# Two attention stages: batches 2 to 5 in a hardware loop instead of written out

**Profiler page.** How to read it: one execution, slowest core, us unless ns; L and a number is a source line. 1 busy time by engine, 2 the same in 40 slices (tenths; PEclk the granted TensorE clock), 3 DMA queues, 4 the chain that set the end, 5 groups by cost and what they waited for, 6 DMA issues and landing times. The chain is left out here.

```text
span 626.6 us, 14129 instructions
## 1 busy us (share of the span) xinstructions
PE 414.6 (66%) x5030; PEld 305.6 (49%) x5030; DVE 367.5 (59%) x865; ACT 257.5 (41%) x523; POOL 297.7 (48%) x565
## 2 busy tenths in 40 slices
PE   4486899889635100899993057786876995556674
PEld 3254566555425000799993024554543653334454
DVE  3254677667566700367671126776755875599883
ACT  1154666556402100566661115665644674322221
POOL 2784667664144677011112575556455412346531
PEclk9987999999955555799998558899888899578995
DMA  6889200000030111222221000000000000000000
GB/s 179 286 288 414 102 3 4 2 3 3 3 135 1 38 50 46 66 80 77 77 69 43 17 7 11 18 19 19 6 14 18 2 3 2 1 0 18 8 17 25
DMA packets 26178, 34.04 MB, mean 54 GB/s; under 512 B 3440, under 2 KB 21376, under 8 KB 25344
## 3 DMA queue, kind: packets, MB, share of 16 engines
q1 hardware_dynamic: 22976, 28.71, 13.4%
q0 software_dynamic: 2048, 4.20, 2.2%
q10 hardware_dynamic: 1088, 0.26, 0.2%
HBM read 17.65 MB, written 15.52 MB: 53 GB/s over the span
## 5 line engine op out<-in xcount | busy, mean ns | idle before, releaser
L955 DVE TENSOR_REDUCE b_nmax<-b_S 128x4 f32<-128x512 f32 x64 | 43.6, 681 | 26.2 <-PE b_S L1104 25.8
L1032 ACT ACTIVATE b_prob<-b_prob 128x512 f32<-128x512 f32 x64 | 40.5, 633 | 31.4 <-DVE b_prob L957 31.1
L1018 ACT COPY b_pT<-b_T 128x512 f32<-128x512 f32 x64 | 37.4, 584 | 35.7 <-PE b_T L1113 35.6
L1113 PE MATMUL b_T<-con,b_prob 128*128 128x128 f32 x256 | 43.2, 295 | 9.9 <-ACT b_pT L1018 9.9
L1113 PEld LDWEIGHTS b_T<-con,b_prob 128*128 128x128 f32 x256 | 30.9, 149 | 33.6 <-issue 18.9
L1572 ACT ACTIVATE e_hid<-e_H,b1T 128x256 f32<-128x256 f32 x92 | 36.1, 477 | 25.3 <-PE e_H L1642 25.3
L957 DVE TENSOR_TENSOR b_prob<-b_S,b_nmax 128x512 f32<-128x512 f32 x64 | 44.2, 691 | 2.2
L1363 POOL COPY e_w<-w 128x512 f32 x23 | 14.1, 619 | 65.6 <-PE e_Y L1653 65.6
L445 POOL COPY a_V<-a_vtok 32x128 f32<-32x128 f32 (+1 forms) x128 | 36.7, 287 | 17.9 <-ACT a_gz L631 12.7
L1653 PE MATMUL e_Y<-e_w,e_hid 128*128 128x128 f32 x368 | 44.8, 275 | 0.1
L1653 PEld LDWEIGHTS e_Y<-e_w,e_hid 128*128 128x128 f32 x368 | 42.8, 192 | 0.3 <-ACT e_hid L1572 0.3
(11 more groups left out here) (329 smaller groups left out, 1115.3 us busy)
## 6 DMA issues: line engine op xcount, KB each, us to landing
expert_rows<-w SPq DMA_DIRECT2D x4, 2048.0 KB, 15.0
e_rows_in<-expert_rows SPq DMA_DIRECT2D x23, 128.0 KB, 2.1
expert_rows<-e_y SPq DMA_DIRECT2D x23, 128.0 KB, 1.8
rows<-modulation SPq DMA_DIRECT2D x1, 2048.0 KB, 11.0
w<-in_L_ffn_W SPq DMA_DIRECT2D x1, 2048.0 KB, 16.0
gates<-modulation SPq DMA_DIRECT2D x2, 512.0 KB, 4.8
e_rows<-modulation SPq DMA_DIRECT2D x1, 1024.0 KB, 4.6
out<-x SPq DMA_DIRECT2D x8, 128.0 KB, 1.8
```

What stands on the lines that cost most here:

```text
L955: link(nc.vector.tensor_reduce(mx, s3, AX, ALU.max))
L1018: nc.scalar.copy(pT[:, u, :], bankT[:]).then_inc(s_pT, 1)
L1032: nc.scalar.activation(prob[:, k % 4, :], prob[:, k % 4, :], ACT.Exp).then_inc(s_prob, 1)
L1113: last = nc.tensor.transpose(bankT[:, P * i:P * i + P], prob[:, r, P * i:P * i + P], ident)
```

**Starting point.**

- median of 3 runs: 628.63 us (627.13 to 629.15)
- profiled execution, its own time: 628.63 us
- span of its trace: 626.6 us, 14129 instructions
- TensorE matmul / weight load busy: 414.6 us (66%) / 305.6 us (49%)
- VectorE / ScalarE / GpSimd busy: 367.5 us (59%) / 257.5 us (41%) / 297.7 us (48%)
- mean granted TensorE clock: 0.833
- second attention, first and last score matmul: 371.6 and 515.9 us
- instruction queues: 40 packets, 0.66 MB, and 26 packets, 0.21 MB

**Reference program.**

```python
h = _layernorm(x) * (1 + ca) + sa
x = x + ga * _L0_attn_ref(h, ...)   # windows of 32, 16 heads, plus attention to 64 pooled latents
h = _layernorm(x) * (1 + cb) + sb
x = x + gb * _L0_ffn_ref(h, ...)    # 8 experts, top 2
h = _layernorm(x) * (1 + ca) + sa
x = x + ga * _L1_attn_ref(h, ...)   # windows of 64, 16 heads
h = _layernorm(x) * (1 + cb) + sb
x = x + gb * _L1_ffn_ref(h, ...)    # blockwise FP4 quantised gated FFN
return x
```

**Change tried.** In both attention stages each of the four engines' programs goes through `run` instead of `spell`, and the chains of GpSimd and VectorE are told how many counts a pair of batches takes. `spell` is removed.

```diff
-def spell(eng, slots, slot, prologue, ahead=1, after=2):
-
-    prologue()
-    for b in range(-ahead, B + after):
-        for k in range(slots):
-            slot(b, k, b % 2)
...
# attention0
+            link.per_pair = 2 * 6
-            spell(pool, NU, slot, prologue)
+            run(pool, NU, slot, prologue, [link])
+            link.per_pair = 2 * (NU + 4)
-            spell(dve, NU, slot, prologue)
+            run(dve, NU, slot, prologue, [link])
-            spell(act, NU, slot, lambda: None)
+            run(act, NU, slot, lambda: None)
-            spell(pe, NU, slot, lambda: None)
+            run(pe, NU, slot, lambda: None)
...
# attention1
+            link.per_pair = 2 * 6
-            spell(pool, NU, slot, prologue)
+            run(pool, NU, slot, prologue, [link])
+            link.per_pair = 2 * (NU + 3)
-            spell(dve, NU, slot, prologue)
+            run(dve, NU, slot, prologue, [link])
-            spell(act, NU, slot, prologue)
+            run(act, NU, slot, prologue)
-            spell(pe, NU, slot, lambda: None)
+            run(pe, NU, slot, lambda: None)
```

**Forecast.** Attention was taken as bound by TensorE with the ring of waits scores, shift, exponential, transpose, copy. Register work 3 us, TensorE 3 us, jumps and entries under 1 us: +6 to +7 us on 628.6, predicted 634.5 us, 80% range 624 to 648.

**Effect.** Slower: a run takes 0.87% more time than it did.

The looped kernel takes 633.37 us (median of 6 runs, 632.33 to 636.0) against 628.4 us for the kernel before (6 runs, 627.13 to 629.27). The ratio is 1.0087, 95% interval 1.0061 to 1.0112: slower by 0.9%, 5.0 us. Measured once more beside other kernels it was 632.43 against 627.64 us, ratio 1.0076, interval 1.0057 to 1.0096.

The account below looks back on a forecast made before the run.

Parts of the forecast that it names:

- 0.4 us of register work on each of eight batches: Both attention stages, batches 2 to 5: about twice the last stage's waits, so 0.4 us per looped batch, 3 us.
- TensorE, short of issue, pays a further 0.4 us per batch: TensorE in the looped attention batches: already short of issue, a further 0.4 us per batch, 3 us, net of dropped waits.
- Loop entry and jumps under 1 us together: Both attention stages: the two jumps back and the loop entries cost under 1 us together.
- The way to the other side: Gaps before L741, mainly redundant bank waits: dropping them saves 1 us on eight batches, 621 us; faster by over 0.3%: 0.2.
- The last stage's loop as a ruler: Last stage, VectorE's L1847: 9.27 us per looped batch against 9.08 us outside, so looping costs 0.19 us per batch.

**Why the prediction was right in its total and wrong in its parts.**

**The total.** Forecast were 634.5 us with 624 to 648 us around it, and slower by over 0.3% with a chance of 0.66. Measured were 633.37 against 628.4 us, ratio 1.0087. The direction and the size came out, by a sum whose parts were wrong: about 3 us for waits on eight batches and 3 us for TensorE, where only the second stage's four batches carry the loss, most of it from VectorE and GpSimd. That 634.5 lies 1.1 us from the measured time is luck.

**The main cause.** In the second attention stage two engines on the path, VectorE and GpSimd, got register instructions behind waits on their own results. The four batches there that are now looped take 87.48 us instead of 84.12 us. With VectorE's program alone looped they take 85.61 us, with GpSimd's alone 85.60 us: 1.5 us each. With all four engines looped there, and the first stage written out, they take 86.58 us, so the two don't simply add. On VectorE the subtraction follows its maximum after 0.80 to 0.83 us instead of 0.71 to 0.73 us, because the value of its second wait is computed only once its first wait is over. With that register instruction moved ahead of the maximum, and no instruction fewer, the step is 0.72 us again, the four batches take 85.81 us, and the whole kernel is 0.21% above before instead of 0.76 to 0.87%, though measured in another set of runs. On GpSimd two such waits and the jump back come before the gather on which each batch waits, and its row numbers are ready 0.2 us later in a batch, 0.45 to 0.65 us in the one behind the jump. That these two are GpSimd's whole cost is inferred: its loop as a whole was run, its waits and its jump were not run apart.

**"0.4 us of register work on each of eight batches."** The price was carried over from the last stage's loop, 0.19 us per batch, doubled for the number of waits. On VectorE not the number of waits counts but which of them hold a register instruction behind them on the path. The second stage paid 0.84 us per batch in the mean. The first paid nothing in net: with its loop alone the kernel took 627.13 us against 628.79 us, and its four batches went from 66.35 to 64.94 us in the kernel after. VectorE's steps grew there as well, from 4.27 to 4.73 us in a batch of six, but TensorE sets the pace, busy 27 of 30 us.

**"TensorE, short of issue, pays a further 0.4 us per batch."** This step was wrong. In the second stage TensorE's loop was not run alone, but VectorE's and GpSimd's alone cost 1.5 us each, and all four engines' together 2.5 us, which leaves no room for 1.6 us of TensorE's. The prediction took a batch of the first stage for 14 us, five starts in 70 us; batches there take 15.90 to 17.14 us. One without a long pause takes 15.90 us before and 15.87 to 15.95 us after. TensorE came out ahead in one batch: written out, its stream of matmuls stops for 1.02 us in the middle of a run of products, and on the loop's second trip it doesn't. The stretch fetched 6 packets of instructions instead of 14, and the second trip none. The trace agrees as far as it goes: a pair of batches is some 1,100 matmul and weight load records there, and the batch in which TensorE jumps back takes 15.95 us, without a stall.

**"Loop entry and jumps under 1 us together."** Right in size for what can be seen; loop entry was not measured by itself. The one jump that shows on the path is GpSimd's in the second stage, a gap of 0.41 us. The gap before VectorE's first maximum behind its jump is 0.34 us against 0.33 us.

**The way to the other side: redundant bank waits behind the gaps before the latent transposes.** Those gaps were put down to "issue" and read as the price of up to five waits per bank. With the waits reduced to one, the gap stays: TensorE's matmul idles 0.62 to 0.71 us there in the looped batches where it idled 0.73 us. One such matmul before and after:

```profile
94.54 0.41 PE L741 MATMUL a_J<-con,a_OLl 128*128 128x128 f32 x2 [0.73 <-DVE a_local L540]
95.95 0.44 PE L735 MATMUL a_J<-con,a_OLl 128*128 128x128 f32 x2 [0.64 <-DVE a_local L534]
```

The prediction read the label of the weight load in front of it, "issue". The matmul itself names VectorE's `a_local` in both traces, so the trace before already spoke against the sequencer. After, the weight load names it too. "Issue" had meant that the profile named no releaser, not that the sequencer was at work. With VectorE's register instructions moved ahead of its waits the gap shrinks to 0.53 to 0.62 us, as it should if it is a wait for VectorE. The waits before, 60 to 130 us (total, times, longest):

```profile
PEld a_J L741 <- issue: 4.6, 5, 0.9
...
PE a_J L741 <- DVE a_local L540: 3.6, 5, 0.7
```

and after, 62 to 132 us:

```profile
PEld a_J L735 <- DVE a_local L534: 3.6, 4, 1.0
...
PEld a_J L735 <- issue: 0.9, 1, 0.9
```

**The last stage's loop as a ruler.** It gave 9.27 us per looped batch and 9.08 us outside. In the trace after, the same program in the same stage gives 9.32 and 8.77 us, from these lines of VectorE's timeline:

```profile
559.59 0.88 DVE L1843 TENSOR_TENSOR q_u<-q_gu,q_sg 128x704 f32<-128x704 f32 x1
...
596.88 0.87 DVE L1843 TENSOR_TENSOR q_u<-q_gu,q_sg 128x704 f32<-128x704 f32 x1
...
605.65 0.88 DVE L1843 TENSOR_TENSOR q_u<-q_gu,q_sg 128x704 f32<-128x704 f32 x1
```

The difference of 0.19 us moved to 0.55 us with no change to the stage. Nor was it a difference of loop against no loop. Of the last looped batch and the one behind it, before (stretch, length, TensorE, its weight loads, VectorE, ScalarE, GpSimd busy, granted clock, DMA share, GB/s):

```profile
584.85:592.95 8.10, 4.87 (x26) 3.55 (x26) 8.10 (x20) 2.41 (x6) 3.50 (x4) 1.00 0.06 16
592.95:602.03 9.08, 7.24 (x30) 4.70 (x30) 7.72 (x19) 2.04 (x5) 4.13 (x5) 0.81 0.05 15
```

The four looped batches take 9.68, 8.80, 10.49 and 8.10 us at granted clocks of 0.74, 1.00, 0.67 and 1.00, and the batch behind them has less work on VectorE, 7.72 us against 8.10 to 8.80 us. At full clock two looped batches are shorter than the one outside the loop. The mean of 9.27 us mixes clocks, and the two kinds of batch do not have the same work, so no price can be read from it.

**What stays open.** With either stage looped alone the kernel is 0.22% faster and 0.31% slower than before; with both it is 0.76 to 0.87% slower. The traces show 3.4 us in the second stage and 1.4 us back in the first; where the rest of the 5 us arises is not settled. Of the second stage's 3.4 us, 1.8 us lie in batch 4 alone: it takes 21.61 us before, 21.61 us with VectorE alone looped and 21.68 us with this stage alone looped, but 23.15 to 23.40 us in the three traces with both stages looped; with this stage all written out beside a looped first stage it takes 22.24 us, and with GpSimd alone looped 22.55 us. Why is not shown. The granted clock over the four batches is 0.90 in the traces before and after, so its mean does not explain the difference.

**What to carry to other kernels.**

On VectorE a loop cost where a register instruction sat behind a wait on the path, about 0.09 us each time, not where registers were computed while the engine worked. So look at each engine's instruction list for a wait that is carried by a register instruction, and have the value computed before the work that is waited for. Written out code is not free either: here every batch's code was fetched, and one pause of TensorE went away with that fetch, though a similar pause turned up behind the loop. A price read from another stage's loop has to be read at equal clock and equal work. A gap labelled "issue" is not yet a sequencer at its limit: see what the matmul behind the weight load names, and whether the gap shrinks when the instructions around it do.

**What the runs showed of the hardware that had not been expected.**

- A register instruction between a wait and the next VectorE operation adds 0.08 to 0.10 us to a step of 0.72 us (0.77 to 0.83 us, depending on the slot, where it was 0.69 to 0.73 us). Ahead of the wait it adds nothing (0.69 to 0.73 us).
- On GpSimd, a wait on its own result with a value from a register leaves a gap of 0.17 to 0.18 us where a constant leaves 0.07 to 0.09 us (from 449.95 to 450.04 us in the trace before). The jump back shows as 0.41 to 0.45 us there; on VectorE (gap of 0.34 us against 0.33 us) and TensorE (batch of 15.95 us against 15.90 us) it doesn't show.
- Written out code stopped TensorE for 1.02 us inside a run of matmuls without any wait, after the same matmul in four traces, and for 1.30 to 1.58 us ahead of the last matmul of such a run in the four others. The cause is not shown.
